# A fused attention and feed-forward block: weight chunks' places laid over ended keys and values, last three chunks scaled in place, one query unit moved

### Which function is being tuned?

```python
x = x + tanh(g_xattn) * attention(layernorm(x), context)   # 16 heads of 96, 4 key/value heads, 768 keys
x = x + tanh(g_ffn) * ffn(layernorm(x))
# ffn: Wg, Wu (1792 x 512), Wd (512 x 1792) = NF4_CODE[codes] * absmax of each block of 64
# h = silu(x Wg^T) * (x Wu^T); result h Wd^T
```

### Which lines change?

Chunks 0 to 2 are loaded over the first sequence's keys and values, chunk 3 over the first half of the second sequence's keys (it is issued at position 38). The two parts of the keys become one tile, with a gap behind the first sequence's values, so that places and tiles line up. Chunks 11 to 13 are multiplied straight into their places and are not stored and loaded. Sixteen of the 80 steps in attention move into the feed-forward part. A group's third query unit moves one position on. The normalized rows shrink to two tiles, and the output is formed in a place of the chunks.

```diff
@@ -78,11 +78,15 @@
 HI_TO = [sum(unit[0] in HAS_HI for unit in (UNITS + LEAD_UNITS)[:u]) for u in range(NU + 1)]
 
 
-Q_AT = {q: PERIOD * (q // OC - 1) + q % OC - (q // OC > 1) for q in range(OC, NQ)}
+NORM_LATER = (3, 1)
+
+
+
+Q_AT = {q: PERIOD * (q // OC - 1) + (q % OC if q < 2 * OC else (-1, 0, 2)[q % OC]) for q in range(OC, NQ)}
 ITEMS = [(at, 0, "q", q) for q, at in Q_AT.items()]
 WO_AT = [PERIOD * n + 13 - 4 * (n == GROUPS - 1) for n in range(GROUPS)]
 ITEMS += [(WO_AT[n] + r, 1, "wo", BR * n + r) for n in range(GROUPS) for r in range(BR)]
-ITEMS += [(33, 1, "x2", 0), (36, 1, "x2", 1), (53, 1, "x2", 2), (53, 2, "x2", 3)]
+ITEMS += [(39, 1, "x2", 0), (40, 1, "x2", 1), (53, 1, "x2", 2), (53, 2, "x2", 3)]
 ITEMS.sort()
 ITEM = {item[2:]: n for n, item in enumerate(ITEMS)}
 
@@ -117,7 +121,9 @@
 STEPS = [(i, j) for i in range(MT) for j in range(KINKS)]
 STEP_AT = {step: k for k, step in enumerate(STEPS)}
 UNIT_STEPS = {u: 1 for u in range(NU - 13, NU - 1)}
-ATT_STEPS = [2, 1, 2] * 16 + [1] * AHEAD + [2] * 7
+ATT_STEPS = [1, 1, 2] * 16 + [1] * 4 + [2] * 8 + [4] + [3] * 4
+
+DIRECT = MT - 3
 
 
 def dequant_places():
@@ -138,9 +144,14 @@
 MADE, DONE_AT = dequant_places()
 
 
-WF_LOAD = [max(DONE_AT[m] + 4, NCH // B + LAG + 1 if m < 2 else NCH - 1 if m < 4 else NCH if m < AHEAD else
-               NCH + LAST_OF[m - AHEAD] + 2) for m in range(MT)]
-WF_SPLIT = [at + 2 if m >= AHEAD else NCH + m - 2 if m >= 2 else NCH - 8 + 3 * m for m, at in enumerate(WF_LOAD)]
+
+HALF_KEYS = NCH - NCH // B // 2
+WF_LOAD = [max(DONE_AT[m] + 4, NCH // B + LAG + 1 if m < 3 else HALF_KEYS + 2 if m == 3 else NCH if m < AHEAD else
+               NCH + LAST_OF[m - AHEAD] + 2)
+           for m in range(DIRECT)]
+WF_SPLIT = [at + (1 if at >= NCH + 2 * AHEAD else 2) if m >= AHEAD else NCH + m - 2 if m >= 4 else NCH - 8 + 3 * m
+            for m, at in enumerate(WF_LOAD)]
+WF_SPLIT += [max(DONE_AT[m] + 1, WF_SPLIT[-1] + 1 + m - DIRECT) for m in range(DIRECT, MT)]
 
 WO_LOAD = [0] + [WO_AT[n - 1] + BR for n in range(1, GROUPS - 2)] + [WO_AT[GROUPS - 4] + BR + 1, WO_AT[GROUPS - 3] + BR]
 WO_HI = [at + 2 for at in WO_LOAD]
@@ -163,7 +174,7 @@
         bank = ctx.enter_context(nc.psum_tensor("bank", [P, 8, 512], F32))
 
         xres = sb(fixed, "xres", [P, RT, D], F32)
-        xhat = sb(fixed, "xhat", [P, RT, D], F32)
+        xhat = sb(fixed, "xhat", [P, BR, D], F32)
         xT = [sb(fixed, f"xT_{s}", [P, DC, ROWS], F32R) for s in ("hi", "lo")]
         ident = sb(fixed, "ident", [P, P], F32)
         stats = sb(fixed, "stats", [P, RT, 6], F32)
@@ -196,8 +207,11 @@
 
         kT, v = [None] * B, [None] * B
         for b in range(B):
-            kT[b] = [sb(att_kv, f"kT_{s}_{b}", [HD + 1, KV, KEYS], F32R) for s in ("hi", "lo")]
+            kT_parts = sb(att_kv, f"kT_{b}", [HD + 1, KV, 2, KEYS], F32R)
+            kT[b] = [kT_parts[:, :, part, :] for part in range(2)]
             v[b] = sb(att_kv, f"v_{b}", [P, KT, KV, HD + 1], F32)
+            if b == 0:
+                sb(att_kv, "gap", [P, (3 * 2 * FW - KV * (2 * KEYS + KT * (HD + 1)))], F32)
 
         raw = ExitStack()
         wkv_raw = sb(raw, "wkv_raw", [P, 2, DC, 2 * KV * HD], F32)
@@ -308,6 +322,10 @@
             b = STAGES[t][1]
             return slice(b[0] * SEQ, (b[-1] + 1) * SEQ)
 
+        def out_row(r):
+
+            return wf_raw[:, 2, r // 2, bass.ts(r % 2, D)]
+
         def up_bank(t):
             return t % 2 + (0 if STAGES[t][1] == (0,) else 6)
 
@@ -346,7 +364,9 @@
             on.dma_start(code_in[:, i % HELD, :], codes[i]).then_inc(code_at[i % HELD], 16)
 
         def load_scales(on, i):
-            if i >= 2:
+            if i >= DIRECT + 2:
+                on.wait_ge(w_ready, i - 1)
+            elif i >= 2:
                 on.wait_ge(w_stored[i % 2], 16 * (i // 2))
             for s in range(2):
                 on.dma_start(scale_in[bass.ts(s, P // 2), i % 2, :], absmax[i, s:s + 1, :].to_broadcast([P // 2, FW])
@@ -357,10 +377,12 @@
             on.dma_start(weights[i], scale_in[:, i % 2, :]).then_inc(w_stored[i % 2], 16)
 
         def load_wf(on, m):
-            if m < 2:
+            if m < 3:
                 on.wait_ge(pv_done, NCH // B)
+            elif m == 3:
+                on.wait_ge(st_done, HALF_KEYS)
             elif m < AHEAD:
-                on.wait_ge(pv_done if m >= 4 else st_done, NCH)
+                on.wait_ge(pv_done if m >= 5 else st_done, NCH)
             else:
                 on.wait_ge(y_done, LAST_OF[m - AHEAD] + 1)
             on.wait_ge(w_stored[m % 2], 16 * (m // 2 + 1))
@@ -432,10 +454,11 @@
                     spread_reciprocals(n)
                 for i in range(MT):
                     if k == DONE_AT[i] + 2:
-                        store_chunk(sp, i)
+                        if i < DIRECT:
+                            store_chunk(sp, i)
                         if i + HELD < MT:
                             load_codes(sp, i + HELD)
-                    if k == DONE_AT[i] + 4 and i + 2 < MT:
+                    if k == DONE_AT[i] + (4 if i < DIRECT else 2) and i + 2 < MT:
                         load_scales(sp, i + 2)
                 for q in range(WQ_RING + 2, NQ):
                     if k == Q_AT.get(q - WQ_RING, -1) + 1:
@@ -443,12 +466,12 @@
                 for n in range(GROUPS):
                     if k == WO_LOAD[n]:
                         load_wo(sp, n)
-                for m in range(MT):
+                for m in range(DIRECT):
                     if k == WF_LOAD[m]:
                         load_wf(sp, m)
             for r in range(RT):
                 sp.wait_ge(res_done, r + 1)
-                sp.dma_start(out[bass.ts(r, P), :], xhat[:, r, :]).then_inc(out_done, 16)
+                sp.dma_start(out[bass.ts(r, P), :], out_row(r)).then_inc(out_done, 16)
             sp.wait_ge(out_done, 16 * RT)
 
         @block.tensor
@@ -485,7 +508,7 @@
                 if kind in ("x", "x2"):
                     pe.wait_ge(xhat_done, i + 1 + (RT if kind == "x2" else 0))
                     for c in range(DC):
-                        mm = pe.transpose(o[:, bass.ts(c, P)], xhat[:, i, bass.ts(c, P)], ident[:, :])
+                        mm = pe.transpose(o[:, bass.ts(c, P)], xhat[:, i % BR, bass.ts(c, P)], ident[:, :])
                 elif kind == "q":
                     b, g = divmod(i // OC, KV)
                     pe.wait_ge(wq_lo, i + 1)
@@ -667,7 +690,10 @@
                 act.copy(wo_places[n][0][:, 0], wo_places[n][1][:, 1]).then_inc(wo_hi, 1)
 
             def round_wf(m):
-                act.wait_ge(wf_in[m], 16)
+                if m < DIRECT:
+                    act.wait_ge(wf_in[m], 16)
+                else:
+                    act.wait_ge(w_ready, m + 1)
                 act.copy(wf[:, m % AHEAD, 0, :], wf_raw[:, m % AHEAD, 1, :]).then_inc(wf_hi, 1)
 
             def bend_steps(place):
@@ -752,7 +778,7 @@
                 link(dve.scalar_tensor_tensor(out=rstd[:, sl], in0=newton[:, 1, sl], scalar=1.5, in1=rr,
                                               op0=ALU.add, op1=ALU.mult))
                 for r in range(RT)[sl]:
-                    dve.tensor_scalar(xhat[:, r, :], xres[:, r, :], meanvar[:, r, 0:1], rstd[:, r:r + 1],
+                    dve.tensor_scalar(xhat[:, r % BR, :], xres[:, r, :], meanvar[:, r, 0:1], rstd[:, r:r + 1],
                                       ALU.subtract, ALU.mult).then_inc(xhat_done, 1)
 
             def take_out(kind, i, o):
@@ -820,7 +846,7 @@
 
             def finish(r):
                 dve.wait_ge(y_done, NS + r)
-                dve.scalar_tensor_tensor(out=xhat[:, r, :], in0=bank[:, down_bank(r), :],
+                dve.scalar_tensor_tensor(out=out_row(r), in0=bank[:, down_bank(r), :],
                                          scalar=gate_tanh[:, 1:2], in1=xres[:, r, :], op0=ALU.mult, op1=ALU.add
                                          ).then_inc(res_done, 1)
 
@@ -838,6 +864,7 @@
                     dve.wait_ge(x_in[1], 16)
                     variances(slice(BR, RT))
                 if u == FIRST + 4:
+                    dve.wait_ge(unit_done, UNIT_AT["x", BR - 1] + 1)
                     normalize(slice(BR, RT), 2)
                 if 0 <= u - len(UNITS) < TILES:
                     maximum(0, u - len(UNITS))
@@ -864,7 +891,7 @@
                     invert_sums(n)
                 for at, _, kind, i in ITEMS:
                     group, r = divmod(i, BR)
-                    if kind == "wo" and group % KV == KV - 1 and at + 1 == k:
+                    if kind == "wo" and group % KV == KV - 1 and at + NORM_LATER[group // KV] == k:
                         r += group // KV * BR
                         normalize(slice(r, r + 1), B + 1 + r)
                 items(k, 1)
@@ -885,7 +912,7 @@
                     dve.tensor_tensor(hT[1][:, t % 2, cols], hid[:, cols], f32(hT[0][:, t % 2, cols]),
                                       ALU.subtract).then_inc(h_lo, 1)
                 for m in range(MT):
```

(12 more changed lines are left out.)

### What does the profiler show before the change?

How to read it: one execution, slowest core, us unless ns; L and a number is a source line. 1 busy time by engine, 2 the same in 40 slices (tenths; PEclk the granted TensorE clock), 3 DMA queues, 4 the chain that set the end, 5 groups by cost and what they waited for, 6 DMA issues and landing times.

```text
span 450.3 us, 5361 instructions
## 1 busy us (share of the span) xinstructions
PE 421.6 (94%) x2008; PEld 331.4 (74%) x2008; DVE 240.1 (53%) x393; ACT 284.7 (63%) x279; POOL 173.9 (39%) x118
## 2 busy tenths in 40 slices
PE   5999888989999999999898998899599899999997
PEld 5999687666777776777676775566488798888875
DVE  3987556536463473544577644721469534533334
ACT  4365969299975678858857848987553479422010
POOL 5022033054961853929637606929044030400000
PEclk9999999989999999999999999999899999999999
DMA  8960102765635757368735448454474247340002
GB/s 278 335 182 6 43 25 70 227 194 111 212 105 165 182 182 181 83 192 251 231 96 204 88 140 226 160 157 167 142 219 148 63 167 256 140 135 6 0 1 93
DMA packets 24906, 65.99 MB, mean 147 GB/s; under 512 B 9392, under 2 KB 9648, under 8 KB 24880
## 3 DMA queue, kind: packets, MB, share of 16 engines
q1 hardware_dynamic: 24880, 65.65, 47.6%
HBM read 53.48 MB, written 12.09 MB: 146 GB/s over the span
## 4 chain that ended last, share of the span: by engine, by line
PE 73%; DVE 10%; DMA 8%; ACT 5%; issue 2%; SPq 1%; DVEq 0%
PE bank L458 15%; PE bank L460 14%; PE bank L459 14%; PE bank L570 14%; PE bank L536 4%; PE bank L556 4%; PE bank L552 4%; DMA den<-oS 4%; PE bank L553 4%; ACT code_in L683 3%; DVE negmax L804 2%; DMA qT_hi<-negmax 2%; DMA wq_raw<-in_wq_t 1%; DVE hT_lo L885 1%; DVE wf L773 1%
## 5 line engine op out<-in xcount | busy, mean ns | idle before, releaser
L683 ACT ACTIVATE code_in<-code_in 128x1536 f32<-128x1536 f32 (+1 forms) x112 | 165.8, 1484 | 1.3
L916 POOL TENSOR_TENSOR scale_in<-code_in,scale_in 128x1536 f32<-128x1536 f32 x14 | 50.1, 3576 | 105.0 <-ACT code_in L683 105.0
L570 PE MATMUL bank<-prob,v 128*97 128x512 f32 x192 | 90.2, 593 | 0.0
L804 DVE TENSOR_REDUCE negmax<-bank 128x1 fp32r<-128x768 f32 x64 | 61.1, 955 | 40.3 <-PE bank L536 40.1
L707 ACT ACTIVATE prob<-bank 128x1024 f32<-128x1024 f32 x48 | 48.8, 1016 | 41.9 <-PE bank L556 41.7
L458 PE MATMUL bank<-xT_hi,wf 128*128 128x256 f32 (+1 forms) x160 | 52.6, 329 | 1.5 <-DVE wf L773 0.9
L536 PEld LDWEIGHTS bank<-kT_hi,qT_hi 96*128 96x128 f32 x128 | 36.8, 313 | 23.0 <-DVE negmax L804 13.4
L536 PE MATMUL bank<-kT_hi,qT_hi 96*128 96x512 f32 (+1 forms) x128 | 45.8, 439 | 7.6 <-DVE negmax L804 6.6
L460 PE MATMUL bank<-xT_hi,wf 128*128 128x256 f32 (+1 forms) x160 | 52.2, 326 | 0.0
L459 PE MATMUL bank<-xT_lo,wf 128*128 128x256 f32 (+1 forms) x160 | 52.0, 325 | 0.0
L570 PEld LDWEIGHTS bank<-prob,v 128*97 128x97 f32 x192 | 29.9, 164 | 28.0 <-issue 26.6
(11 more groups left out here) (102 smaller groups left out, 855.1 us busy)
## 6 DMA issues: line engine op xcount, KB each, us to landing
code_in<-in_codes SPq DMA_DIRECT2D x14, 768.0 KB, 6.6
scale_in<-in_absmax SPq DMA_DIRECT2D x28, 384.0 KB, 5.8
ffn_weights<-scale_in SPq DMA_DIRECT2D x14, 768.0 KB, 4.5
wf_raw<-ffn_weights SPq DMA_DIRECT2D x14, 768.0 KB, 4.9
wq_raw<-in_wq_t SPq DMA_DIRECT2D x24, 256.0 KB, 6.0
wo_raw<-in_wo_t SPq DMA_DIRECT2D x7, 768.0 KB, 7.4
rB<-softmax_sums SPq DMA_DIRECT2D x16, 192.0 KB, 3.4
ctx_raw<-in_ctx_t SPq DMA_DIRECT2D x8, 256.0 KB, 7.0
```

The lines of the kernel that those rows point to most:

```text
L570: mm = pe.matmul(bank[0:HD + 1, 6, :], v[b][:, t, g, :], prob[:, k % RING, a, :], start=t == 0, stop=t == KT - 1)
L683: act.activation(src.bitcast(F32), src if j == 0 else src.bitcast(F32), ACT.Prelu, bias=bias, scale=scale, alpha=alpha).then_inc(bent, 1)
L804: dve.tensor_reduce(negmax[:, n % 2, t:t + 1], bank[:, 4:6, :].rearrange("p a n -> p (a n)")[:, 0:KEYS], AX.X, ALU.max, negate=True).then_ ...
L916: pool.tensor_tensor(scale_in[:, i % 2, :], code_in[:, i % HELD, :].bitcast(F32), scale_in[:, i % 2, :], ALU.mult).then_inc(w_ready, 1)
```

### How fast was the old version?

| | before |
|---|---|
| device time, median of 3 (lowest to highest) | 454.97 us (454.72 to 456.22) |
| the profiled execution's own time | 452.04 us |
| its span | 450.3 us |
| TensorE matmul busy | 421.6 us (94%), 2008 matmuls |
| VectorE, ScalarE, GpSimd busy | 240.1, 284.7, 173.9 us |
| mean granted TensorE clock | 0.991 of full speed |

### What was expected?

TensorE was taken to bound the kernel, 421.6 us busy of a 450.3 us span, so only idle time and lower-clock matmuls could change. Credits 6.4 + 0.9 + 1.2 = 8.5 us gave 446.5 us, range 443.5 to 450.5 us.

### What happened to the run time?

The edit saved 1.3% of the run time.

The changed kernel took 448.98 us (median of 4 runs, 448.58 to 450.09) against 454.85 us before (454.41 to 456.22): a ratio of 0.987, 95% interval 0.9842 to 0.9898, or 5.9 us less. The forecast was 446.5 us in a range of 443.5 to 450.5.

What follows compares the result with a forecast made beforehand.

Steps and rivals of the forecast that it cites:

- The bulk loads hold up the row sum, VectorE waits for it, TensorE idles at the hand-over: Hand-over to feed-forward: moving two weight chunks ahead regains 4.9 us idle plus 1.5 of 1.8 us clock, 6.4 us.
- nothing bulky is left ahead of it: Last row sum's transfer: chunks 2 and 3 issue ten to twenty positions earlier; chunks 4 and 5 already stood behind it.
- The last chunks skip store and reload: Last gate matmul: its wait for a weight split goes, credit 0.9 us.
- Attention is relieved (1.2 us), and GpSimd's products remain off the path: Attention: sixteen activations of 1.48 us leave, third query unit leaves crowded position, credit 1.2 us; GpSimd's 3.6 us products harmless.
- The other side: Query unit 1.5 us late for six groups, feed-forward ScalarE stall some 4 us: about 456.5 us; slower by over 0.3%, 0.04.

### Why was the prediction right, though it credited too much?

The change made the kernel 1.3% faster, 5.9 us, where 8.5 us were forecast. **The main cause is that two 768 KB weight loads no longer stand in the queue ahead of the last softmax row sum: with these loads put back at their old place, and the rounding and splitting of one of the two chunks with them, the ratio to the kernel before rose from 0.987 to 0.998, 5.0 us (give or take 1.5).** With the loads early and only that rounding and splitting put back the ratio was 0.9877, so it is the transfers.

- *The bulk loads hold up the row sum, VectorE waits for it, TensorE idles at the hand-over (credit 6.4 us).* Right in mechanism, and in size too as far as the runs can tell. In the two traces the idle 4.88 us and the loss to a clock of 0.94 and 0.95 (1.8 us) do vanish. The run with the loads put back gives 1.4 us less than the credit, which is within its uncertainty. There the row sum's transfer took 7.5 us, not 10.2, and the hole was 3.6 us: before the change a store of 768 KB and a load of codes had also been issued, in the microsecond ahead of the loads (308.43 and 308.90 us), while with the loads put back the profile shows neither in the 4 us ahead of them. That these made the old hole longer is argued, not tried. The forecast's "nothing bulky is left ahead of it" (the loads are issued 20 and 9 positions earlier) held at the hand-over, where the transfer took 3.2 us in the changed kernel; but the early loads stand ahead of an earlier row sum, near 212 us, and a hole of 1.52 us behind it was absent with two loads put back. On how transfers share a queue, the Trainium skill ("DMA: Bandwidth & Descriptors", section "Two DMAs through the same engine are not ordered") says that one queue's descriptors start in order on each engine. The traces fit this, though they show no single descriptor: this kind of transfer took 2.0 us at its shortest, and 7.5 and 10.2 us behind bulk.
- *The last chunks skip store and reload (0.9 us).* The wait of 0.89 us before the last gate product is gone, but the longest of the four output transfers took 2.8 us, against 2.1 us before, and 0.45 us is lost waiting for a split near 340 us. Little of the term is left. Why that transfer is longer was not tried.
- *Attention is relieved (1.2 us), and GpSimd's products remain off the path.* This is the step that failed. The sum counted what the change takes away and not what it lets coincide. TensorE's idle time in attention fell by 0.6 us in the traces (5.9 to 5.3 us), but 3.5 us were lost to the clock. The change moved the first sequence's second layer norm two positions on and so put two one-column operations of VectorE beside GpSimd's weight splits of 1.30 and 3.45 us. They took 1.29 and 3.38 us instead of 0.16, the next maximum was late, and TensorE idled 3.1 us. Its granted clock was 0.91 and 0.74 in the two stretches of 10 us that hold the hole and what follows, 3.5 us more (0.09 and 0.26 of 10 us each). With these norms two further positions on the ratio was 0.9761, 4.9 us less than the changed kernel (give or take 1.5). Back in the old place they gained nothing (0.9867). There they now met GpSimd's product of 3.49 us, which the steps moved out of attention had shifted to that place. So both moves, that of the norm and that of the steps, made collisions. The kernel before had a smaller one there, with operations of 0.33 and 0.66 us and a hole of 1.33 us.
- *What the change did give in attention.* With the collision cured, TensorE idled 1.8 us from 100 us to the end of attention, where it had idled 5.9 us before, among it 1.73 us behind a weight split of VectorE that took 4.17 us beside a product of GpSimd; in the changed kernel and in the cured one such a split took 1.73 us. So the relief would have been some 4.1 us, and all of it was lost again to the collision. Which part of the change brought it (fewer steps, the late norms) was not separated. The moved query unit did not: with it put back, attention idled less.
- *The other side (the third query unit late by 1.5 us in each of six groups, ScalarE overfull near the end).* The first showed only in small: five holes of 0.14 us, absent with the unit put back, where the kernel took a ratio of 0.9833 (0.9796 to 0.987). That overlaps 0.987. The second did not show. From 350 to 430 us TensorE was busy throughout. ScalarE was busy 57.5 of these 80 us, and 8.2 us of 8.3 in its fullest stretch, as forecast. A stall did come, from a third side that the forecast had not named.

That the total fell inside the range is partly luck: a relief in attention of over three times the credit and a collision that was not counted nearly cancelled. The two traces give the hand-over 6.7 us, attention 0.6 us less 3.5 us, and the end 0.4 us less 0.7 us. That is 3.5 us, where the spans differ by 3.3 us. The timed difference is 5.9 us, and how the rest divides among the terms is not shown.

### What carries over to other kernels?

A small transfer that an engine waits for should be issued ahead of bulk loads, not behind them: look at what stands just before it in the queue, stores included, and when a bulk load is moved, at the small transfers behind its new place. When an operation of VectorE is moved, or work that sets when GpSimd runs, read GpSimd's timeline at that place, however tiny VectorE's operation is: it may last as long as the operation beside it, and what waits behind it in VectorE's order pays. A hole in TensorE is to be priced with the lower clock behind it, which here cost from about half as much as the hole itself to a quarter more.

### What did the runs show of the hardware?

- An operation of VectorE on a single column, both inputs in SBUF, took 3.38 us beside a GpSimd operation of 3.45 us, and 0.16 us with GpSimd idle. The Trainium skill ("SBUF — State Buffer", section "🔬 SBUF: two separate sides") says that the two engines share a port pair as an exclusive lock, held for a whole instruction, and that a VectorE operation with two SBUF inputs contends for it. The traces agree. The maximum, which reads PSUM alone, took 0.96 us in the middle of a GpSimd product of 3.49 us (at 239.91 us, norms one position behind), as everywhere else, and the reciprocal, with one input, 0.18 us in the middle of one of 3.46 us (at 280.36 us, before the change).
- It works both ways: before the change VectorE's 4.17 us split was held by a GpSimd product, and GpSimd's next operation, usually 3.47 us, then showed 5.00 us. A profiled duration here contains the time for which the operation was held:

```profile
279.55 3.46 POOL L916 TENSOR_TENSOR scale_in<-code_in,scale_in 128x1536 f32<-128x1536 f32 x1
282.96 5.00 POOL L954 TENSOR_TENSOR wo<-wo_raw,wo 128x1536 fp32r<-128x1536 f32 x1
```

```profile
280.46 4.17 DVE L773 TENSOR_TENSOR wf<-wf_raw,wf 128x1536 fp32r<-128x1536 f32 x1
```

- Behind a hole of only 2.6 us the granted clock fell to its lower level (1.2 GHz of 2.4) for a while, in every trace that has such a hole. What that cost differed: 1.6 us with the norms one position behind (0.96 over 220 to 250 us and over 250 to 260 us), 3.5 us in the changed kernel, but 1.7 us in the kernel that differs from it only in late splits (0.91 and 0.92 over 250 to 260 and 260 to 270 us), with holes of the same 2.62 and 0.51 us. So the length of the hole alone does not set the price. Shorter holes mostly cost no clock: one of 1.52 us did not (1.00 over 200 to 220 us, changed kernel), but in the repeat of that kernel the clock fell to 0.50 in 220 to 222 us, behind one of 1.40 us.
